# Second buffers for probabilities, row maxima and row sums in an eight-core two-layer cross-attention kernel, with newly laid instruction orders

## The chip, the cores and the metric

The kernel runs on the 8 cores of one Trainium2 chip. Each core works on 8 of the 64 batch entries and exchanges nothing with the others. The metric is device time in microseconds (us) of the slowest core. All data are float32; the operands of three products are split into a rounded high part and a low part (`fp32r`), and each product is taken as three matmuls.

## The reference, cut to what matters

Two layers, each an attention of 128 query rows over 77 context rows with 16 heads of 64, followed by an MLP of width 512. Layer 0 (rotary embedding, 4 key and value heads):

```python
h, kv = _rmsnorm(hidden_states, ln1_w), _rmsnorm(kv_states, ln1_w)
q, k, v = h @ Wq, kv @ Wk, kv @ Wv
q, k = _apply_rope(q, cos_q, sin_q), _apply_rope(k, cos_k, sin_k)
scores = einsum('bhqd,bhkd->bhqk', q, k) / sqrt(HD) + attention_mask
probs = softmax(scores)
hidden = residual + einsum('bhqk,bhkd->bhqd', probs, v) @ Wo
x = _rmsnorm(hidden, ln2_w)
out = hidden + (silu(x @ Wgate) * (x @ Wup)) @ Wdown
```

Layer 1 takes that output as its query stream. Its scores have a content term, a relative-position term (shifted by the query's row) and a segment term:

```python
ac = einsum('bqnd,bcnd->bnqc', q + content_bias, k)
bd = _rel_shift(einsum('bqnd,brnd->bnqr', q + position_bias, r), C)
ef = einsum('bqnd,snd->bnqs', q + segment_bias, segment_encoding)
probs = softmax((ac + bd + where(segment, ef1, ef0)) / sqrt(D) - NEG * mask)
ffn_in = _layernorm(einsum('bnqc,bcnd->bqnd', probs, v) @ Wo + x)
out = _layernorm(relu(ffn_in @ W1 + b1) @ W2 + b2 + ffn_in)
```

## The kernel before

There is no scheduler at run time: for each engine the program holds one straight list of calls, written out by hand as the output of an ordering, and engines meet only through counting semaphores that each call waits on and raises. A call that waits holds everything behind it on its engine. The number in brackets is the batch entry, and a second number the half or quarter of the heads.

In layer 0 a batch entry goes through these calls. TensorE does `project` (queries, three split matmuls, L85 to L87) and `project_kv` (keys and values, the same lines, into PSUM bank 2). ScalarE copies them out scaled by the row's root mean square (`evict_q`, L1100, and `evict_kv`). VectorE and GpSimd rotate (`rope_sin`, `rope_cos`, `rope`, L1595; `rope_keys`). TensorE transposes (`transpose_q`, L373; `transpose_k`, L364), ScalarE copies (`evict_qt`, L1070; `evict_k`, L1066), and TensorE forms `scores0` (L382), in two halves of eight heads. VectorE adds the mask into P (`mask`, L1552) and takes the negated row maximum into MX0 (`row_max`); ScalarE takes exponentials in place in quarters of four heads (`exps`, L1093); VectorE sums into RS0, inverts (`sums`) and multiplies P (`weigh`, L1570); TensorE transposes the probabilities (`transpose_probs`, L389), ScalarE copies them to PT (`evict_probs`, L1053), and the value product (L396), the output projection and the MLP follow. The second norm of layer 0 needs a power on GpSimd (`rstd_mlp`, L2143), then `normed` on ScalarE (L1078), a transpose (`transpose_normed0`), `evict_normed` (L1082) and `gate` (L417) and `up0` (L423). The power of the first norm is `rstd_x` (L2130).

Layer 1 runs the same softmax chain on the same P, with MX1 and RS1; there the first write of P is `add_scores` (L1714), scores plus a table T. Before it, `positions` forms relative-position products for four entries at once, which go to HBM and come back shifted by their row (BD), and GpSimd adds a table (`masked_positions`, L2171) and forms a segment table (`segments`, L2165); VectorE adds the two (`add_positions`, L1708). The table WM is made in the same way once: VectorE gathers two columns (`bias_columns`), SP stores the table, loads it back shifted (L283), and GpSimd adds to it (`mask_table`, L2155).

P, MX and RS exist once, for all entries of both layers. PSUM has eight banks: scores of the four quarters use banks 0, 1, 6 and 7, and the transposes of the probabilities the same bank of the quarter, so `scores0` of an entry stands behind the transposes of the entry before it. Bank 2 holds keys and values, then the transposed keys.

In the first part TensorE also runs `keep_busy` calls, pairs of matmuls of ones into bank 7 whose result nobody reads; they are numbered and have fixed places in the list. ScalarE's first work is to round weights and inputs to their high parts (`weight_high_q`, `weight_high_kv`, `context_high`), while VectorE forms the low parts (`weight_low_kv`, L1629) and GpSimd those of the inputs (`context_low`, L2135).

Of the kernel before, what the change touches and what calls it, by code (L numbers as in the profile page):

```python
# [12 lines left out]
ALU = mybir.AluOpType  # L13
ACT = mybir.ActivationFunctionType
# [93 lines left out]
def build(nc, d, out):  # L108
    with ExitStack() as ctx:
# [17 lines left out]
        P, PT, AT, HT = sb("P", [128, NH * C]), sb("PT", [C, NH, S]), sb("AT", [128, CC * S]), sb("HT", [128, FC, S])  # L127
# [17 lines left out]
        wq, wqs = part(P, 0, [NH * D]), parts("wq", [128, NH * D])  # L145
# [11 lines left out]
        MX0, RS0 = sb("MX0", [128, NH]), sb("RS0", [128, NH])  # L157
# [20 lines left out]
        DS, MX1, RS1 = sb("DS", [128, NH]), sb("MX1", [128, NH]), sb("RS1", [128, NH])  # L178
        P, T = (x[:, :].rearrange("p (n c) -> p n c", c=C) for x in (P, T))
# [121 lines left out]
        def _(pe):  # L301
# [84 lines left out]
            def transpose_probs(m, n, s):  # L386
                pe.wait_ge(s["p_normed"], 2 * m + n // 2 + 1)
                for slot in range(4 * n, 4 * n + 4):
                    mm = nc.tensor.transpose(ps[0:C, S_BANKS[n], (slot % 4) * S:(slot % 4 + 1) * S], P[:, slot, :], ident[:, :])  # L389
                mm.then_inc(s["pt_ready"], 1)  # L390
# [135 lines left out]
            keep_busy(8)  # L526
            keep_busy(4)
            project_kv(0)
# [7 lines left out]
            transpose_k(0)  # L536
            project_relative(1)
            keep_busy(23)
            scores0(0, 0)
            project_relative(2)  # L540
            transpose_q(0, 1)
            project_kv(1)
# [4 lines left out]
            project(1, 0)  # L547
            project_relative(3)
            project(1, 1)
# [26 lines left out]
            scores0(1, 1)  # L576
            pe.wait_ge(g["key_out"], 3)
            position_biases(0, 3)
            pe.wait_ge(a["s_masked"], 3)
            project(2, 0)  # L580
            pe.wait_ge(g["key_out"], 4)
            project_out(0, 0, a)
            project(2, 1)
            project_kv(2)
# [4 lines left out]
            project_out(0, 1, a)  # L589
            pe.wait_ge(g["w_out"], 2)  # L590
            position_biases(1, 3)
            keep_busy(22)
# [122 lines left out]
            transpose_k(6)  # L715
            transpose_q(6, 1)
            scores0(6, 0)
            project_kv(7)
# [309 lines left out]
        def _(act):  # L1028
# [60 lines left out]
            def exps(f, q, s):  # L1089
                act.wait_ge(s["s_max"], 2 * f + q // 2 + 1)  # L1090
                MX = MX0 if s is a else MX1
                for n in range(4 * q, 4 * q + 4):
                    last = nc.scalar.activation(P[:, n, :], P[:, n, :], ACT.Exp, bias=MX[:, n:n + 1])  # L1093
# [93 lines left out]
            weight_high_q(1)  # L1187
            weight_high_kv()
            context_high(0)
# [26 lines left out]
            evict_k(1)  # L1216
            split_high(2)
            context_high(1)
# [166 lines left out]
            evict_x1(6)  # L1385
            gather_queries(1, 1)
            normed(7)
# [148 lines left out]
        def _(dve):  # L1536
# [8 lines left out]
            def mask(f, k):  # L1545
# [6 lines left out]
                nc.vector.tensor_tensor(P[:, 8 * k:8 * k + 8, :].rearrange("p (u n) c -> p u n c", u=2), sc, mk,  # L1552
                                        ALU.add).then_inc(a["s_masked"], 1)

            def row_max(f, k, s):
                dve.wait_ge(s["s_masked" if s is a else "s_added"], 2 * f + k + 1)
                MX = MX0 if s is a else MX1
# [773 lines left out]
```

## Time and profile before

| | |
|---|---|
| runs shown | 297.65, 298.05, 297.94 us; median 297.94 |
| profiled execution, its own time | 297.46 us |
| span of the slowest core (core 1) | 295.6 us |
| spans of the cores | 295.0 to 295.6 us |
| instructions of a core | 6711 |
| busy: TensorE, VectorE, ScalarE, GpSimd | 275.0, 220.8, 208.0, 116.5 us |

The span is counted from the first to the last instruction of a core; the execution's own time is 1.86 us longer. PE is TensorE's matmuls, PEld its weight loads, DVE VectorE, ACT ScalarE, POOL GpSimd, SP the engine that issues most DMAs. A row of a timeline reads: start, duration, engine, line, operation, output<-inputs, sizes, and in square brackets how long the engine was idle before it and what it then waited for. "issue" stands for no wait that the profile shows. A float32 matmul of the program is two instructions in the rows.

### The profile page before, as it was taken

The numbers are of one execution on the slowest core, as the hardware profiler recorded it, in microseconds if no ns is written. First come the engines' busy times: TensorE is split into PE (matmuls) and PEld (weight loads), VectorE is DVE, ScalarE is ACT, GpSimd is POOL, SyncE is SP. The second block draws the span as 40 slices with busy tenths as digits, with TensorE's granted clock in tenths as the row PEclk, the third lists the DMA queues.
The fourth block names the chain that finished last, engine by engine and source line by source line (L and its number), as shares of the span: only waits on it lengthen the run. The fifth ranks groups of instructions, "written<-read, shape, count | busy, mean of one in ns | idle before, by whom it ended". The sixth has DMA issues, their size and how long they took to land.

```text
span 295.6 us, 6711 instructions; the slowest of 8 cores (295.0 to 295.6 us)
## 1 busy us (share of the span) xinstructions
PE 275.0 (93%) x2536; PEld 233.9 (79%) x2536; DVE 220.8 (75%) x435; ACT 208.0 (70%) x582; POOL 116.5 (39%) x115
## 2 busy tenths in 40 slices
PE   8899999899999989999889999999999899899972
PEld 8789676678788667878887987878988798788871
DVE  1897769687777969788763788686769888787934
ACT  2578888878759567775674167867788697798931
POOL 0437335272543465533003481430327563344131
PEclk9999999999999999999999999999999999999999
DMA  6999100103007400000996321266770303000000
GB/s 133 281 303 302 43 0 2 37 1 68 10 2 237 88 19 2 12 1 12 240 239 182 96 80 33 86 146 145 197 227 10 126 18 111 4 18 2 0 11 27
DMA packets 15079, 26.26 MB, mean 89 GB/s; under 512 B 5523, under 2 KB 10952, under 8 KB 14920
## 3 DMA queue, kind: packets, MB, share of 16 engines
q1 hardware_dynamic: 14528, 25.60, 31.4%
q8 instruction: 20, 0.33, 0.5%
q10 hardware_dynamic: 520, 0.24, 0.3%
q14 instruction: 11, 0.09, 0.1%
HBM read 16.54 MB, written 9.29 MB: 87 GB/s over the span
## 4 chain that ended last, share of the span: by engine, by line
PE 65%; ACT 13%; DMA 7%; DVE 7%; issue 4%; SPq 2%; POOL 1%; POOLq 0%; DVEq 0%; ACTq 0%
PE ps L389 8%; ACT P L1093 6%; PE ps L404 6%; PE ps L489 5%; PE ps L382 5%; PE ps L396 5%; PE ps L474 5%; PE ps L453 3%; PE ps L85 3%; PE ps L323 3%; DMA bd_scratch<-ev 3%; PE ps L442 2%; DMA rope_k<-in_rope_dram 2%; PE ps L87 2%; DMA BD<-bd_scratch 2%
## 5 line engine op out<-in xcount | busy, mean ns | idle before, releaser
L1093 ACT ACTIVATE P<-P,MX 128x77 f32<-128x77 f32 x256 | 68.2, 350 | 5.8 <-DVE MX L1558 5.4
L1053 ACT COPY PT<-ps 77x512 f32<-77x512 f32 x64 | 35.8, 585 | 16.0 <-PE ps L389 15.8
L389 PE MATMUL ps<-ident,P 128*77 128x128 f32 x256 | 35.9, 277 | 3.1 <-DVE P L1570 3.1
L1563 DVE TENSOR_REDUCE RS<-P 128x8 f32<-128x616 f32 x32 | 25.3, 792 | 15.1 <-ACT P L1093 14.6
L389 PEld LDWEIGHTS ps<-ident,P 128*77 128x77 f32 x256 | 28.8, 148 | 7.9 <-DVE P L1570 2.7
L404 PE MATMUL ps<-wo,AT 128*128 128x128 f32 x256 | 33.7, 277 | 0.0
L404 PEld LDWEIGHTS ps<-wo,AT 128*128 128x128 f32 x256 | 31.3, 192 | 1.7 <-issue 0.8
L1570 DVE TENSOR_TENSOR P<-P,RS 128x616 f32<-128x616 f32 x32 | 29.0, 906 | 0.7
L2171 POOL TENSOR_TENSOR BD<-BD,WM 128x1232 f32<-128x1232 f32 x8 | 20.8, 2602 | 19.3 <-DMA BD<-bd_scratch 19.3
L2111 POOL TENSOR_TENSOR T<-QE,rope_q 128x1024 f32<-128x1024 f32 x7 | 17.3, 2478 | 27.3 <-ACT QE L1100 27.3
L1558 DVE TENSOR_REDUCE MX<-P 128x8 f32<-128x616 f32 x32 | 25.3, 792 | 0.9
L2165 POOL TENSOR_TENSOR T<-segf,DS 128x1232 f32<-128x1232 f32 x8 | 19.3, 2415 | 16.1 <-DVE P L1714 10.2
L1057 ACT COPY AT<-ps 128x512 f32<-128x512 f32 x32 | 18.7, 588 | 9.6 <-PE ps L489 5.9
L2175 POOL TENSOR_TENSOR rs<-ve,halfneg 128x1 f32<-128x1 f32 x16 | 9.9, 620 | 35.4 <-DVE ve L1746 32.1
L1552 DVE TENSOR_TENSOR P<-ps,MK 128x616 f32<-128x616 f32 x16 | 12.8, 798 | 8.8 <-PE ps L382 8.8
L382 PE MATMUL ps<-KT,QT 64*128 64x77 f32 x256 | 17.7, 277 | 1.2 <-ACT QT L1070 1.0
L474 PEld LDWEIGHTS ps<-KT,QC 64*128 64x128 f32 x256 | 15.5, 187 | 4.0 <-ACT PT L1053 1.5
L474 PE MATMUL ps<-KT,QC 64*128 64x77 f32 x256 | 17.9, 279 | 0.7 <-ACT PT L1053 0.7
L382 PEld LDWEIGHTS ps<-KT,QT 64*128 64x128 f32 x256 | 15.7, 187 | 3.6 <-issue 2.0
L1714 DVE TENSOR_TENSOR P<-ps,T 128x616 f32<-128x616 f32 x16 | 12.8, 799 | 6.6 <-PE ps L474 6.4
L2143 POOL TENSOR_TENSOR rs<-ms,halfneg 128x1 f32<-128x1 f32 x8 | 4.6, 576 | 32.5 <-DVE ms L1617 32.5
L396 PE MATMUL ps<-PT,VA 77*64 77x512 f32 x64 | 16.7, 613 | 0.5 <-ACT PT L1053 0.5
(158 smaller groups left out, 640.5 us busy)
## 6 DMA issues: line engine op xcount, KB each, us to landing
bd_scratch<-ev SPq DMA_DIRECT2D x32, 216.0 KB, 3.5
BD<-bd_scratch SPq DMA_DIRECT2D x8, 848.5 KB, 5.6
w_scratch<-BD SPq DMA_DIRECT2D x1, 1648.0 KB, 8.0
wo<-in_wo_dram SPq DMA_DIRECT2D x2, 512.0 KB, 7.8
WM<-w_scratch SPq DMA_DIRECT2D x1, 616.0 KB, 6.0
P<-in_wq_dram SPq DMA_DIRECT2D x2, 256.0 KB, 4.5
ev<-in_wr_dram SPq DMA_DIRECT2D x1, 512.0 KB, 6.0
XR<-in_x_dram SPq DMA_DIRECT2D x8, 64.0 KB, 2.2
```

Source lines behind the costliest of these rows:

```text
L382: mm = nc.tensor.matmul(ps[:, S_BANKS[2 * k + u], i * C:(i + 1) * C], QT0[half(u), 4 * k + i, :], KT0[half(u), k, :], start=True, stop=True)
L389: mm = nc.tensor.transpose(ps[0:C, S_BANKS[n], (slot % 4) * S:(slot % 4 + 1) * S], P[:, slot, :], ident[:, :])
L396: mm = nc.tensor.matmul(ps[half(u), k, :], VA0[m % 2][:, 2 * k + u, :], PT[:, 8 * k + 4 * u:8 * k + 4 * u + 4, :], start=True, stop=True)
L404: mm = nc.tensor.matmul(ps[:, 5 if s is a else 4, 0:H], AT[:, c, :], (wo0 if s is a else t["wo1"])[:, c, :], start=(c == 0), stop=(c == CC ...
L474: mm = nc.tensor.matmul(ps[:, S_BANKS[2 * k + u], i * C:(i + 1) * C], QC[f % 2][half(u), 4 * k + i, :], KT1[half(u), 4 * k + i, f % KB, :] ...
L1053: nc.scalar.copy(PT[:, 4 * n:4 * n + 4, :], ps[0:C, S_BANKS[n], :].rearrange("c (n q) -> c n q", n=4)).then_inc(s["pt_out"], 1)
L1093: last = nc.scalar.activation(P[:, n, :], P[:, n, :], ACT.Exp, bias=MX[:, n:n + 1])
L1558: nc.vector.tensor_reduce(MX[:, 8 * k:8 * k + 8], P[:, 8 * k:8 * k + 8, :], AX.X, ALU.max, negate=True).then_inc(s["s_max"], 1)
L1563: nc.vector.tensor_reduce(RS[:, h], P[:, h, :], AX.X, ALU.add).then_inc(s["sum_ready"], 1)
L1570: nc.vector.tensor_tensor(P[:, h, :], P[:, h, :], bcast_last(RS[:, h], C), ALU.mult).then_inc(s["p_normed"], 1)
L2165: nc.gpsimd.tensor_tensor(T[:, :, :], bcast_mid(seg[:, :], NH), bcast_last(DS[:, :], C), ALU.mult).then_inc(e["t_seg"], 1)
L2171: nc.gpsimd.tensor_tensor(BD[f % 2][:, :, 0:C], BD[f % 2][:, :, 0:C], WM[:, :, :], ALU.add).then_inc(e["bd_masked"], 1)
```

## The change

P, MX0, RS0, MX1 and RS1 become pairs, and every reader and writer takes the buffer of its batch entry's parity. No instruction is added or dropped. The lists of the four engines are laid anew in some 25 places, with four waits changed: two waits for a copy of the keys stand ahead of `project_kv(6)` and `project_kv(7)`, the wait ahead of `project(2, 0)` goes with it, and `scores1(0, 1)` waits for a query copy in place of a segment sum.

```diff
-        P, PT, AT, HT = sb("P", [128, NH * C]), ...
+        P, PT, AT, HT = two("P", [128, NH * C]), ...
-        MX0, RS0 = sb("MX0", [128, NH]), sb("RS0", [128, NH])
+        MX0, RS0 = two("MX0", [128, NH]), two("RS0", [128, NH])
...
-                nc.vector.tensor_tensor(P[:, 8 * k:8 * k + 8, :]...
+                nc.vector.tensor_tensor(P[f % 2][:, 8 * k:8 * k + 8, :]...
...
@@ TensorE
             keep_busy(8)
+            project_kv(0)
             keep_busy(4)
-            project_kv(0)
             keep_busy(21)
...
             transpose_k(0)
+            keep_busy(23)
             project_relative(1)
-            keep_busy(23)
             scores0(0, 0)
+            project_kv(1)
             project_relative(2)
             transpose_q(0, 1)
-            project_kv(1)
             pe.wait_ge(a["qt_out"], 2)
...
             project(1, 0)
+            project(1, 1)
             project_relative(3)
-            project(1, 1)
...
             scores0(1, 1)
+            pe.wait_ge(a["s_masked"], 3)
+            project(2, 0)
             pe.wait_ge(g["key_out"], 3)
             position_biases(0, 3)
-            pe.wait_ge(a["s_masked"], 3)
-            project(2, 0)
             pe.wait_ge(g["key_out"], 4)
             project_out(0, 0, a)
+            project_kv(2)
             project(2, 1)
-            project_kv(2)
...
             project_out(0, 1, a)
+            keep_busy(22)
             pe.wait_ge(g["w_out"], 2)
             position_biases(1, 3)
-            keep_busy(22)
...
             gate(0)
+            project_kv(3)
             pe.wait_ge(a["q_out"], 7)
             transpose_probs(2, 0, a)
-            project_kv(3)
...
             transpose_probs(3, 0, a)
+            project_kv(4)
             up0(1)
             pe.wait_ge(a["q_out"], 10)
             transpose_probs(3, 1, a)
-            project_kv(4)
...
             scores0(4, 0)
+            project_kv(5)
             pe.wait_ge(e["q_out"], 2)
             transpose_normed0(2)
             scores0(4, 1)
-            project_kv(5)
...
             transpose_q(5, 0)
+            pe.wait_ge(a["kt_out"], 6)
+            project_kv(6)
             transpose_q(5, 1)
             scores0(5, 0)
-            project_kv(6)
...
             transpose_k(6)
+            pe.wait_ge(a["kt_out"], 7)
+            project_kv(7)
             transpose_q(6, 1)
             scores0(6, 0)
-            project_kv(7)
...
-            pe.wait_ge(e["ds_ready"], 2)
-            rows_out(1)
+            pe.wait_ge(e["q_out"], 14)
             scores1(0, 1)
             values(0, 0)
             down0(7)
+            rows_out(1)
@@ ScalarE
             weight_high_q(1)
+            context_high(0)
             weight_high_kv()
-            context_high(0)
...
+            weights_out()
             evict_probs(0, 0, a)
-            weights_out()
             relative_positions(2)
+            evict_k(1)
             evict_keys(0, 0, 4)
...
-            evict_k(1)
+            context_high(1)
             split_high(2)
-            context_high(1)
...
-            weight_high_v()
             evict_probs(6, 2, a)
             evict_probs(6, 3, a)
             evict_k(7)
+            weight_high_v()
...
+            normed(7)
             gather_queries(1, 1)
-            normed(7)
@@ VectorE
+            mask(0, 1)
             scaled_gate_and_up()
-            mask(0, 1)
...
-            bias_columns()
             negative_mask()
             evict_q1(0, 0, 4)
             mean_mlp(2)
+            bias_columns()
...
             attn_residual(2)
+            add_positions(4)
             statistics(0, 2)
-            add_positions(4)
@@ GpSimd
             rope_keys(5)
+            mask_table()
             rstd_mlp(3)
             rstd_x(6)
-            mask_table()
             rope_cos(6)
```

## Rows read from the trace of the kernel before

**Rows 1.** The page: busy us, share of the span, instructions; shares of the chain.

```profile
PE 275.0 (93%) x2536; PEld 233.9 (79%) x2536; DVE 220.8 (75%) x435; ACT 208.0 (70%) x582; POOL 116.5 (39%) x115
...
PE 65%; ACT 13%; DMA 7%; DVE 7%; issue 4%; SPq 2%; POOL 1%; POOLq 0%; DVEq 0%; ACTq 0%
```

**Rows 2.** Waits, whole run, core 1: total us, times, longest us.

```profile
DVE P L1552 <- PE ps L382: 8.8, 13, 1.3
...
DVE P L1714 <- PE ps L474: 6.4, 8, 2.3
...
PE ps L389 <- DVE P L1570: 3.1, 6, 1.1
```

**Rows 3.** Timeline of core 1, start: start us, us, engine, line, operation [idle before].

```profile
9.76 0.45 ACT L1045 CAST ctxT_part_high<-ctxT 128x308 fp32r<-128x308 f32 x1 [0.29 <-DMA ctxT<-in_ctxT_dram]
...
10.34 1.33 DVE L1629 SCALAR_TENSOR_TENSOR wkv_low<-AT,lns,wkv_high 128x512 fp32r<-128x512 f32 x1
...
11.82 0.43 PE L85 MATMUL ps<-wkv_low,ctxT_part_high 128*77 128x512 f32 x1 [0.88 <-DVE wkv_low L1629]
...
12.32 0.64 PEld L307 LDWEIGHTS ps<-ones 128*128 128x128 f32 x4
```

**Rows 4.** All instructions of line L1629 with this operand: ns min, median, max.

```profile
L1629 DVE SCALAR_TENSOR_TENSOR wq_low<-P,lns,wq_high x2: 743/748/752, 5.2 to 8.7; 128x512 fp32r<-128x512 f32 x2
```

**Rows 5.** Timeline of core 1, the weight load ahead of scores0(0,1).

```profile
20.73 0.52 PEld L307 LDWEIGHTS ps<-ones 128*128 128x128 f32 x4 [0.46 <-ACT QT L1070]
```

**Rows 6.** Timeline of core 1, batches 2 and 3, 59 to 67 us.

```profile
59.87 0.15 PEld L85 LDWEIGHTS ps<-wkv_low,ctxT_part_high 128*77 128x77 f32 x1
...
60.44 1.10 PEld L423 LDWEIGHTS ps<-HNT,wgu 128*128 128x128 f32 x8
...
64.31 1.51 DVE L1595 TENSOR_TENSOR T<-T,QB 128x1024 f32<-128x1024 f32 x1
...
66.64 0.42 PEld L373 LDWEIGHTS ps<-ident,T 128*128 128x128 f32 x4 [0.81 <-DVE T L1595]
```

**Rows 7.** Timeline of core 1, two matmuls that waited for ScalarE.

```profile
44.76 0.97 PE L334 MATMUL ps<-QT1b,ones 64*128 64x206 f32 x8 [0.66 <-ACT BD L1137]
...
79.11 1.08 PE L396 MATMUL ps<-PT,VA 77*64 77x512 f32 x4 [0.47 <-ACT PT L1053]
```

**Rows 8.** Timeline of core 1, GpSimd and ScalarE from 101 to 110 us.

```profile
101.72 0.55 POOL L2143 TENSOR_TENSOR rs<-ms,halfneg 128x1 f32<-128x1 f32 x1 [3.20 <-DVE ms L1617]
...
103.50 0.41 ACT L1078 ACTIVATE HN<-XP,rs 128x128 f32<-128x128 f32 x1
...
104.60 2.25 POOL L2155 TENSOR_TENSOR WM<-WM,WC 128x1232 f32<-128x1232 f32 x1 [0.59 <-DMA WM<-w_scratch]
...
106.16 1.11 ACT L1093 ACTIVATE P<-P,MX 128x77 f32<-128x77 f32 x4 [2.25 <-DVE MX L1558]
...
109.91 0.27 ACT L1082 COPY HNT<-ps 128x128 f32<-128x128 f32 x1 [0.32 <-PE ps L410]
```

**Rows 9.** Core 7: the issue of the WM load, and KB and us to landing.

```profile
96.20 0.62 SPq L283 DMA_DIRECT2D WM<-w_scratch  x1
...
WM<-w_scratch SPq DMA_DIRECT2D x1, 616.0 KB, 5.1
```

**Rows 10.** Timeline of core 1, ScalarE around 119 and 125 us.

```profile
119.58 0.29 ACT L1066 COPY KT<-ps 128x154 f32<-128x154 f32 x1 [0.18 <-PE ps L364]
...
125.71 0.69 ACT L1100 ACTIVATE QE<-ps,rstd 128x512 f32<-128x512 f32 x1 [0.15 <-PE ps L87]
```

**Rows 11.** VectorE from 218 to 228 us: core 7 (first two), core 6.

```profile
218.08 2.59 DVE L1759 SCALAR_TENSOR_TENSOR HN<-QT,rs,rows 128x128 f32<-128x128 f32 x1
...
227.68 1.42 DVE L1708 TENSOR_TENSOR T<-T,BD 128x1232 f32<-128x1232 f32 x1
...
219.54 0.35 DVE L1759 SCALAR_TENSOR_TENSOR HN<-QT,rs,rows 128x128 f32<-128x128 f32 x1
...
227.76 1.42 DVE L1708 TENSOR_TENSOR T<-T,BD 128x1232 f32<-128x1232 f32 x1
```

More of the change, by code:

```diff
@@ L124, in build @@
         w_scratch = nc.dram_tensor("w_scratch", [1, S * NH * JW + S], F32, kind="Internal").ap()
-        P, PT, AT, HT = sb("P", [128, NH * C]), sb("PT", [C, NH, S]), sb("AT", [128, CC * S]), sb("HT", [128, FC, S])
+        P, PT, AT, HT = two("P", [128, NH * C]), sb("PT", [C, NH, S]), sb("AT", [128, CC * S]), sb("HT", [128, FC, S])
         QE, QB = sb("QE", [128, NH * D]), sb("QB", [128, NH * D])
@@ L144, in build @@
         lns = sb("lns", [128, 2])
-        wq, wqs = part(P, 0, [NH * D]), parts("wq", [128, NH * D])
+        wq, wqs = part(P[0], 0, [NH * D]), parts("wq", [128, NH * D])
         wkv, wkvs = part(AT, 0, [2 * GKV * D]), parts("wkv", [128, 2 * GKV * D])
@@ L177, in build @@
         QC = two("QC", [128, CC, S])
-        DS, MX1, RS1 = sb("DS", [128, NH]), sb("MX1", [128, NH]), sb("RS1", [128, NH])
-        P, T = (x[:, :].rearrange("p (n c) -> p n c", c=C) for x in (P, T))
+        DS, MX1, RS1 = sb("DS", [128, NH]), two("MX1", [128, NH]), two("RS1", [128, NH])
+        P, T = [x[:, :].rearrange("p (n c) -> p n c", c=C) for x in P], T[:, :].rearrange("p (n c) -> p n c", c=C)
         AT = AT[:, :].rearrange("p (c q) -> p c q", c=CC)
@@ L388, in transpose_probs @@
                 for slot in range(4 * n, 4 * n + 4):
-                    mm = nc.tensor.transpose(ps[0:C, S_BANKS[n], (slot % 4) * S:(slot % 4 + 1) * S], P[:, slot, :], ident[:, :])
+                    mm = nc.tensor.transpose(ps[0:C, S_BANKS[n], (slot % 4) * S:(slot % 4 + 1) * S], P[m % 2][:, slot, :], ident[:, :])
                 mm.then_inc(s["pt_ready"], 1)
@@ L1090, in exps @@
                 act.wait_ge(s["s_max"], 2 * f + q // 2 + 1)
-                MX = MX0 if s is a else MX1
+                MX = (MX0 if s is a else MX1)[f % 2]
                 for n in range(4 * q, 4 * q + 4):
-                    last = nc.scalar.activation(P[:, n, :], P[:, n, :], ACT.Exp, bias=MX[:, n:n + 1])
+                    last = nc.scalar.activation(P[f % 2][:, n, :], P[f % 2][:, n, :], ACT.Exp, bias=MX[:, n:n + 1])
                 last.then_inc(s["p_ready"], 1)
@@ L1551, in mask @@
                 mk = MK[f % 2][:, :].unsqueeze(1).unsqueeze(1).to_broadcast([128, 2, 4, C])
-                nc.vector.tensor_tensor(P[:, 8 * k:8 * k + 8, :].rearrange("p (u n) c -> p u n c", u=2), sc, mk,
+                nc.vector.tensor_tensor(P[f % 2][:, 8 * k:8 * k + 8, :].rearrange("p (u n) c -> p u n c", u=2), sc, mk,
                                         ALU.add).then_inc(a["s_masked"], 1)
@@ L1556, in row_max @@
                 dve.wait_ge(s["s_masked" if s is a else "s_added"], 2 * f + k + 1)
-                MX = MX0 if s is a else MX1
-                nc.vector.tensor_reduce(MX[:, 8 * k:8 * k + 8], P[:, 8 * k:8 * k + 8, :], AX.X, ALU.max, negate=True).then_inc(s["s_max"], 1)
+                MX = (MX0 if s is a else MX1)[f % 2]
+                nc.vector.tensor_reduce(MX[:, 8 * k:8 * k + 8], P[f % 2][:, 8 * k:8 * k + 8, :], AX.X, ALU.max, negate=True).then_inc(s["s_max"], 1)
             def sums(f, k, s):
-                h, RS = slice(8 * k, 8 * k + 8), (RS0 if s is a else RS1)
+                h, RS = slice(8 * k, 8 * k + 8), (RS0 if s is a else RS1)[f % 2]
                 dve.wait_ge(s["p_ready"], 4 * f + 2 * k + 2)
-                nc.vector.tensor_reduce(RS[:, h], P[:, h, :], AX.X, ALU.add).then_inc(s["sum_ready"], 1)
+                nc.vector.tensor_reduce(RS[:, h], P[f % 2][:, h, :], AX.X, ALU.add).then_inc(s["sum_ready"], 1)
                 dve.wait_ge(s["sum_ready"], 2 * f + k + 1)
@@ L1567, in weigh @@
             def weigh(f, k, s):
-                h, RS = slice(8 * k, 8 * k + 8), (RS0 if s is a else RS1)
+                h, RS = slice(8 * k, 8 * k + 8), (RS0 if s is a else RS1)[f % 2]
                 dve.wait_ge(s["sum_inv"], 2 * f + k + 1)
-                nc.vector.tensor_tensor(P[:, h, :], P[:, h, :], bcast_last(RS[:, h], C), ALU.mult).then_inc(s["p_normed"], 1)
+                nc.vector.tensor_tensor(P[f % 2][:, h, :], P[f % 2][:, h, :], bcast_last(RS[:, h], C), ALU.mult).then_inc(s["p_normed"], 1)
             def rope_sin(f):
@@ L1713, in add_scores @@
                 b0 = S_BANKS[2 * k]
-                nc.vector.tensor_tensor(P[:, 8 * k:8 * k + 8, :].rearrange("p (u n) c -> p u n c", u=2),
+                nc.vector.tensor_tensor(P[f % 2][:, 8 * k:8 * k + 8, :].rearrange("p (u n) c -> p u n c", u=2),
                                         ps[:, b0:b0 + 2, 0:4 * C].rearrange("p u (n c) -> p u n c", c=C),
```

## The prediction

> **What bounds the kernel now.** I read the page first. In the chain that ended last TensorE holds 65% of the span, and TensorE is busy for 275.0 of 295.6 us [rows 1]. It has some 20 us of waiting in all, so an order can only gain where one of these waits lies, and costs where it opens a new one. The list of waits says where: the longest in total is transposes of probabilities waiting for the VectorE multiply, 3.1 us in six waits, the longest of them 1.1 [rows 2]. The same list shows what the second buffers could free. Probabilities are written first by two instructions, the mask add and the score add, and both wait for TensorE's scores, 8.8 and 6.4 us [rows 2]; no row waits for an old buffer to be read. Scores of a batch stand on TensorE behind the transposes that read the old probabilities of the same heads, as they share PSUM banks, so the read is over whenever the next write can start. The second buffers alone are therefore worth 0, and cost 0 (no instruction is added). What is left is the moved instructions, read in the timeline of the slowest core, core 1, one by one; core 7, the earliest, serves as the other end.
>
> **The change part by part.** Times are of the profiled execution: span 295.6, its own time 297.46, which is 0.48 under the median of 297.94. Terms are for core 1.
>
> *Start.* ScalarE now rounds the context before the key weights. The context lands just ahead of 9.76 and takes until 10.21; the key weights, 0.72 long, stood ahead of it in idle time and now follow, until 10.93 [rows 3]. Their low part on VectorE then starts at 10.95 instead of 10.34. It took 1.33 beside GpSimd's context split, against 0.75 for its like alone [rows 3, 4], and most of that split is past when it now starts: it ends near 11.8, against 11.67, so +0.15. TensorE stood idle 0.88 there [rows 3]; keep_busy(4) was ahead of that wait and now comes after it, where TensorE runs without a gap up to the first scores: one keep_busy, from 12.32 to the next weight load at 12.88, +0.56 [rows 3]. Sum +0.7. On a core where TensorE never waits here it is 0; at most 1.3, both moves with nothing hidden (0.72 and 0.56).
>
> *project_kv(1)* moves from behind transpose_q(0,1) to ahead of it. Before, it lay in the wait for the query copy, of which 0.46 was still left, until 20.73 [rows 5]. Now the transposes, their copy, a keep_busy and the second scores are later by its length, 0.57, the time between a like one at 59.87 and what follows it at 60.44 [rows 6]. +0.57 on every core. The gate-and-up scaling moves behind mask(0,1) and delays exps(0,2) some 0.35 more; the second transposes of batch 0 stand behind a segment product and keep_busy calls on TensorE, which cover it. 0.
>
> *project_kv(3)* moves into the 1.1 us in which TensorE waited for the first probabilities of batch 2 [rows 2]: -0.57. The next gate is the rope of batch 3, done at 65.82, and its transposes started at 66.64, with the 0.81 between filled by matmuls that were under way, so they can come 0.57 earlier [rows 6].
>
> *Moves that cancel, 0 together, from -0.3 to +0.4.* With project(2,0) first and project_kv(2) ahead of project(2,1), the second query copy is some 0.3 later, as it waits for TensorE; keep_busy(22) now fills the 0.66 wait behind it [rows 7]. The wait of 0.47 that project_kv(4) would fill is for two ScalarE copies that run back to back behind the exponentials [rows 7]; it shortens no copy. project_kv(5) delays mask(4,1) by 0.25 and project(5,0) by nothing. weight_high_v leaves one stretch in which ScalarE waits for TensorE for another. rows_out(1), context_high(1), evict_k(1), weights_out, bias_columns, normed(7) and add_positions(4) only change places with neighbours that nobody waits for; each is under 0.2.
>
> *mask_table on GpSimd* moves ahead of rstd_mlp(3) and rstd_x(6). rstd_mlp(3) ran at 101.72; mask_table waits for the WM transfer and starts at 104.60 for 2.25 [rows 8]. Behind it, rstd_mlp(3) starts about 107.1 (with the 0.25 above, as SP issues the store behind a mask load that waits for mask(4,1)), ends 107.7, and ScalarE's normed(3) ends at 108.15 instead of 103.91. Queued behind normed(3) on ScalarE is exps(5,0), which was ready at 106.16: 2.0 later [rows 8]. Four exponentials, two query copies and four more exponentials lead from there to evict_normed(3), which had 0.32 to spare, and so to gate(3) on TensorE [rows 8]: +1.7. VectorE and TensorE follow by the same amount up to batch 6. project_kv(6), which moves scores0(5,0) by 0.4, lies inside this wait. Where the transfer lands decides the term: on core 1 just ahead of 104.60, on core 7 5.1 us after its issue at 96.20, so at 101.3, where the term is 0 [rows 8, 9]. Bounds 0 and 2.0; I take 1.7, since the slowest core sets the time.
>
> *project_kv(7)* now waits for the copy of the keys, done at 119.87; the second query transposes, which TensorE did meanwhile, come after it [rows 10]. TensorE idles from about 119.4 to 119.9: +0.5. The query copy at 125.71 waited for TensorE already, so the delay passes on [rows 10]. Bounds 0 and 1.0, the delay of scores0(6,0) itself.
>
> Sum: 0.7 + 0.57 - 0.57 + 0 + 1.7 + 0.5 = **+2.9**. Against the profiled execution 300.4, against the median **300.8**.
>
> **The rivals.** *The transfer lands in time.* If WM is there by about 102.8 on the slow cores, the mask_table term falls to 0; for it speaks core 7, against it that core 1 lands 1.8 us too late [rows 8, 9]. The sum is then +1.2: 299.1.
>
> *Other collisions.* Core 7 is 1.46 us ahead of core 6 at 218 to 219.5 and 0.08 at 227.7: it needs 9.60 from the normalisation to add_positions(4), core 6 8.22, since on core 7 a normalisation of 0.35 took 2.59 beside a GpSimd instruction [rows 11]. A shift by 3 us redraws which of them meet. If the late cores get core 7's fate, +1.4: 302.2. The Trainium skill (SBUF — State Buffer, "SBUF: two separate sides") says that a VectorE instruction with two SBUF inputs and a GpSimd instruction that reads SBUF exclude each other for a whole instruction. By that rule such a meeting costs up to a whole GpSimd instruction or nothing; the trace agrees, with 2.59 for 0.35.
>
> *TensorE's queue alone counts* (not slower). If the other engines have slack behind TensorE, each move counts by what it does to TensorE's waits: 0.57 filled in the 1.1, 0.47, 0.56 of the 0.66, and some 0.4 around 105, together -2.0, against 0.56 + 0.57 + 0.5 = +1.6: -0.4, 297.5 [rows 2, 3, 6, 7]. For it speaks TensorE's 65% of the chain and ScalarE's idle 2.25 ahead of exps(5,0) [rows 1, 8]; against it that normed(3) then is 4.2 late. It decides if normed(3) ends before exps(5,0) is ready at 106.16.
>
> **How the numbers follow.** Forecast +2.9: 0.61. Transfer in time: 0.17. Collisions: 0.11. TensorE alone: 0.11. The range goes from 299.0, just under the transfer rival, to 302.5, the collisions and the upper end of the small moves; what is left out is the last rival and some of the first. A measurement of this kernel can tell about 0.2%, 0.6 us, from no change: faster 0.06 and same 0.06 come from the last rival and the lower tail of the first, slower 0.88.
>
> **What would show it.** In the changed profile mask_table must stand ahead of the two GpSimd powers with idle time for WM before it, normed(3) on ScalarE must wait for GpSimd, and gate(3) must start about 2.5 us later on core 1 than before (0.8 brought along); scores0(0,1) must be 1.2 later, the first transposes of batch 2 as well, the second ones only 0.7, and a TensorE wait of 0.5 must lie ahead of project_kv(7). The prediction is wrong if normed(3) finds its power ready, if the shift of 1.2 at 21.4 has gone by 57, or if the stretch from 150 to the end changes its length by over 1 us.

## The result, and the profile after

The changed kernel takes 304.7 us in the median of four runs (301.8 to 305.7), the kernel before 298.0 on the same chip. The ratio, by which all times below are compared, is 1.021 with a 95% interval of 1.016 to 1.026, so some 6.2 us slower, give or take 1.5. Forecast were 300.8, that is +2.9, with a range of 299.0 to 302.5. The direction was right, the size less than half of what was measured, and the runs of the changed kernel differ by 4 us among themselves, those of the kernel before by 0.5. The profiled execution is the quickest of the four, 301.8, so its rows show the lower end of the loss. Executions in a second, slower state, which either kernel shows at times, are left out of every ratio.

The view of cores shows first what a look at one core hides (span, mean granted clock of TensorE). Before, all eight ended at 295.0 to 295.6:

```profile
core 0: 299.3 us, clock 0.992
core 1: 296.3 us, clock 0.998
core 2: 296.4 us, clock 0.995
core 3: 300.0 us, clock 0.990
core 4: 298.4 us, clock 0.994
core 5: 296.0 us, clock 0.994
core 6: 296.5 us, clock 0.996
core 7: 297.8 us, clock 0.996
```

Cores 1, 2, 5 and 6 end 0.7 to 1.2 us later than before; cores 0, 3, 4 and 7 lost 2.8 to 4.4, and the slowest sets the time. A milestone that every core passes, the starts of VectorE's mask adds (L1554) and score adds (L1716), tells where. The table is worked out from the timeline: how much later than before each stretch ended, us, by core.

```
stretch                            core 1  core 4  core 3  core 0  core 7
start to first mask                  0.16    0.62    1.03    1.22    1.66
first to second mask (to 23)         0.65    0.65    0.66    0.66    0.66
second to third mask (to 37)        -0.05    1.49    3.04   -0.07   -0.05
third to fifth mask (to 55)          0.77    0.77    0.78    0.78    0.78
fifth to seventh mask (to 71)       -0.69   -0.68   -0.69   -0.70   -0.69
seventh to twelfth mask (to 108)     0.63    0.60    0.59    0.62    0.62
twelfth to fourteenth (to 127)       0.31    0.31    0.31    2.20    1.39
fourteenth mask to last score add   -1.10   -0.43   -1.24   -0.61   -1.55
sum                                  0.68    3.32    4.48    4.10    2.82
```

Most lines are the same on every core: they come from the orders. Two lines are not, and they hold the large numbers. (The first line is the start of a core, which moves by over 1 us from one execution to the next; the last holds the meetings of VectorE and GpSimd that set the cores apart before as well [rows 11].)

**The first place, 26 to 34 us.** Timeline rows of core 3, then of core 1 (start us, us, engine, line, operation, [idle before <- releaser]): GpSimd's last step of the key rope (L2128) and its query rope (L2113), VectorE's multiply of batch 0's first probabilities (L1572, "weigh" below), and TensorE's transposes of them with the filler behind.

```profile
26.73 0.72 POOL L2128 TENSOR_TENSOR KA<-KA,KR 77x256 f32<-77x256 f32 x1
26.76 3.65 DVE L1572 TENSOR_TENSOR P<-P,RS 128x616 f32<-128x616 f32 x1
27.41 2.34 POOL L2113 TENSOR_TENSOR T<-QE,rope_q 128x1024 f32<-128x1024 f32 x1
30.55 1.19 PE L389 MATMUL ps<-ident,P 128*77 128x128 f32 x8 [1.34 <-DVE P L1572]
31.54 1.91 PE L307 MATMUL ps<-ones 128*128 128x128 f32 x8
```

```profile
26.30 1.40 POOL L2128 TENSOR_TENSOR KA<-KA,KR 77x256 f32<-77x256 f32 x1
26.33 0.79 DVE L1572 TENSOR_TENSOR P<-P,RS 128x616 f32<-128x616 f32 x1
27.66 2.34 POOL L2113 TENSOR_TENSOR T<-QE,rope_q 128x1024 f32<-128x1024 f32 x1
28.62 1.04 PE L389 MATMUL ps<-ident,P 128*77 128x128 f32 x8
29.49 1.06 PE L307 MATMUL ps<-ones 128*128 128x128 f32 x8
```

Read the two starts. On both cores VectorE's weigh is 0.03 us behind GpSimd's step. On core 1 VectorE goes first: 0.79, and GpSimd's 0.72 becomes 1.40. On core 3 GpSimd goes first, its next instruction follows at once, and the weigh waits for both: 3.65. Core 4 has the 3.65 too, the other six 0.79. TensorE then waits 1.34 on core 3, nothing on core 1. Before, the weigh led by 0.42 to 0.43 on all eight cores, so there was nothing to decide; the same two calls on core 1 of the kernel before, whose lines have other numbers:

```profile
24.85 1.00 DVE L1570 TENSOR_TENSOR P<-P,RS 128x616 f32<-128x616 f32 x1
25.27 1.16 POOL L2126 TENSOR_TENSOR KA<-KA,KR 77x256 f32<-77x256 f32 x1
```

Behind the wait core 3 and core 4 differ. Stretches of core 3, then of core 4 (busy us and count of PE, PEld, DVE, ACT, POOL; the granted clock as a share of 2.4 GHz; DMA):

```profile
27.00:30.00 3.00, 2.21 (x19) 2.02 (x19) 3.00 (x1) 2.05 (x9) 2.75 (x2) 1.00 0.86 211
30.00:33.00 3.00, 2.44 (x15) 2.48 (x16) 2.93 (x6) 1.23 (x3) 0.00 (x0) 0.73 0.22 66
33.00:36.00 3.00, 3.00 (x19) 2.70 (x19) 2.90 (x7) 1.74 (x5) 0.00 (x0) 0.70 0.00 0
```

```profile
27.00:30.00 3.00, 2.02 (x18) 1.83 (x17) 3.00 (x1) 1.86 (x9) 2.56 (x2) 1.00 0.75 253
30.00:33.00 3.00, 2.63 (x23) 2.66 (x24) 2.93 (x6) 1.73 (x6) 0.00 (x0) 1.00 0.03 10
33.00:36.00 3.00, 3.00 (x19) 1.38 (x18) 2.90 (x7) 2.99 (x8) 0.42 (x2) 1.00 0.02 5
```

The same stall, 2.21 and 2.02 busy of 3.00; then core 3 has 0.73 and 0.70, that is, half of these stretches and more at 1.2 GHz, and core 4 stays at 2.4 GHz. Eight matmul records of the filler take 1.91 on core 3, 1.06 on core 1. The table has the price: the collision costs 1.49 (core 4), and the fall of the clock behind it another 1.55 (core 3). In the profiled execution of the kernel before no core shows a granted clock under 0.99 before 285 us.

**The second place, 104 to 117 us.** Rows of core 1, then of core 0: the mask table (L2157) and the inverse root (L2145) on GpSimd, normed(3) and, on core 1, the exponentials behind it on ScalarE (L1080, L1095), gate(3) on TensorE (L417).

```profile
104.54 2.25 POOL L2157 TENSOR_TENSOR WM<-WM,WC 128x1232 f32<-128x1232 f32 x1 [4.88 <-DMA WM<-w_scratch]
106.75 0.55 POOL L2145 TENSOR_TENSOR rs<-ms,halfneg 128x1 f32<-128x1 f32 x1
107.33 0.40 ACT L1080 ACTIVATE HN<-XP,rs 128x128 f32<-128x128 f32 x1 [1.62 <-POOL rs L2145]
107.92 1.11 ACT L1095 ACTIVATE P<-P,MX 128x77 f32<-128x77 f32 x4 [0.19 <-DVE MX L1560]
111.38 1.16 PE L417 MATMUL ps<-HNT,wgu 128*128 128x128 f32 x8 [0.61 <-ACT HNT L1084]
```

```profile
106.05 2.25 POOL L2157 TENSOR_TENSOR WM<-WM,WC 128x1232 f32<-128x1232 f32 x1 [5.42 <-DMA WM<-w_scratch]
108.83 0.40 ACT L1080 ACTIVATE HN<-XP,rs 128x128 f32<-128x128 f32 x1 [2.16 <-POOL rs L2145]
111.40 0.33 PE L410 MATMUL ps<-ident,HN 128*128 128x128 f32 x1 [0.78 <-DVE QT1a L1697]
112.58 1.16 PE L417 MATMUL ps<-HNT,wgu 128*128 128x128 f32 x8 [0.85 <-ACT HNT L1084]
113.57 1.85 PE L423 MATMUL ps<-HNT,wgu 128*128 128x128 f32 x8
111.00:114.00 3.00, 1.75 (x12) 1.56 (x13) 1.87 (x4) 3.00 (x13) 2.55 (x2) 0.94 0.11 28
114.00:117.00 3.00, 3.00 (x16) 3.00 (x16) 2.83 (x6) 1.01 (x4) 0.77 (x1) 0.50 0.00 0
```

This is what was forecast: the table ahead of the roots with idle time for the transfer, normed(3) waiting for GpSimd (0.65 to 2.99 by core; before, it waited for none [rows 8]). But on core 1 it costs nothing that is seen: gate(3) waits 0.61, and 0.62 there when the table is moved back (third experiment). The exponentials of batch 5 behind normed(3) waited for VectorE until 107.92, as their mask add came 1.77 later than before, and normed(3) was done at 107.73: it held up nothing. On core 0 it costs 0.24 more, on core 7 1.1. Core 0 lost 1.89 more than core 1 in this stretch, the rest of it, some 1.6, by the clock: after two waits of 0.78 and 0.85 (0.78 and 0.35 in the kernel before) it is 0.50 throughout 114 to 117, and up0(3) takes 1.85 instead of 1.06.

### The profile page after: what moved, and what is told of

Same layout as the page of the kernel before. It is cut to its first block, busy times and chain, and to the rows that moved or that the text cites. A ratio compares the mean times of both kernels' runs of the same rounds, so it can differ in the third digit from the quotient of the medians.

```text
span 300.0 us, 6712 instructions; the slowest of 8 cores (296.0 to 300.0 us)
## 1 busy us (share of the span) xinstructions
PE 278.0 (93%) x2536; PEld 236.5 (79%) x2536; DVE 221.4 (74%) x435; ACT 207.6 (69%) x582; POOL 116.7 (39%) x115
## 4 chain that ended last, share of the span: by engine, by line
PE 70%; ACT 12%; DVE 9%; DMA 3%; issue 3%; SPq 1%; POOL 0%; POOLq 0%; DVEq 0%; ACTq 0%
PE ps L389 9%; PE ps L404 7%; ACT P L1095 6%; PE ps L396 5%; PE ps L489 5%; PE ps L474 5%; PE ps L382 4%; PE ps L442 4%; PE ps L453 3%; PE ps L323 3%; DVE P L1572 3%; PE ps L85 3%; DMA ctxT<-in_ctxT_dram 2%; PE ps L417 2%; PE ps L373 2%
## 5 line engine op out<-in xcount | busy, mean ns | idle before, releaser
L1095 ACT ACTIVATE P<-P,MX 128x77 f32<-128x77 f32 x256 | 68.2, 350 | 4.9 <-DVE MX L1560 4.6
L1572 DVE TENSOR_TENSOR P<-P,RS 128x616 f32<-128x616 f32 x32 | 29.7, 928 | 0.7
L2113 POOL TENSOR_TENSOR T<-QE,rope_q 128x1024 f32<-128x1024 f32 x7 | 17.4, 2479 | 30.1 <-ACT QE L1102 30.1
L1554 DVE TENSOR_TENSOR P<-ps,MK 128x616 f32<-128x616 f32 x16 | 12.8, 798 | 10.2 <-PE ps L382 10.1
L307 PE MATMUL ps<-ones 128*128 128x128 f32 x104 | 17.4, 328 | 2.1 <-DVE ones L1545 1.4
L307 PEld LDWEIGHTS ps<-ones 128*128 128x128 f32 x104 | 16.4, 240 | 2.6 <-DVE ones L1545 1.4
L1716 DVE TENSOR_TENSOR P<-ps,T 128x616 f32<-128x616 f32 x16 | 12.8, 799 | 6.8 <-PE ps L474 6.7
```

The lines of the kernel that those rows point to most:

```text
L307: nc.tensor.matmul(ps[:, 7, 0:128], ones[:, :], ones[:, :], start=True, stop=True)
L1095: last = nc.scalar.activation(P[f % 2][:, n, :], P[f % 2][:, n, :], ACT.Exp, bias=MX[:, n:n + 1])
L1572: nc.vector.tensor_tensor(P[f % 2][:, h, :], P[f % 2][:, h, :], bcast_last(RS[:, h], C), ALU.mult).then_inc(s["p_normed"], 1)
```

## The experiments

Ratios are to the kernel before, run in turns on the same chip, with 95% intervals; us are the ratio times 298. Theory A, formed on these rows: two collisions, made by VectorE's swap and GpSimd's mask table, each with a loss of TensorE's clock behind it on some cores, make most of the loss. Rival B: TensorE's own reorderings do. Rival C: the mask table alone.

**1. VectorE's swap undone** in the changed kernel:

```diff
-            mask(0, 1)
             scaled_gate_and_up()
+            mask(0, 1)
```

> The changed kernel with VectorE's one early swap undone: the gate scaling (L1660) again ahead of the mask of batch 0's second half (L1554). Theory A (two collisions, each with a loss of TensorE's clock behind it on some cores): the weigh of batch 0's first half (L1572, near 26.5) no longer meets GpSimd's query rope (L2113) at the same moment; it takes 0.8 to 1.1 on every core instead of 3.65 on two, the granted clock is 1.00 on all cores from 20 to 60, and the time falls by 1 to 3 us, to 301.5 to 303.5; the stall behind the mask table near 110 stays. Rival B (TensorE's own reorderings cost it all): the time stays at 304 to 306. Rival C (the two collisions are a small part; mask table alone): within 0.7 us of the changed kernel.

Ratio 1.017 (1.015 to 1.020), +5.2 us. The mechanism came as expected: the weigh leads GpSimd by 0.25 to 0.28 and takes 0.83 to 0.86 on all cores, and no clock falls before 110. The time fell by only 1.0, at the edge of what was expected and not clear of the changed kernel's own interval, since in the profile three cores, 1, 2 and 5, now lose their clock at the second place. Core 2 (gate(3) waited 1.96 there; it then took 2.07 instead of 1.16):

```profile
111.00:114.00 3.00, 0.41 (x2) 0.22 (x2) 0.82 (x2) 3.00 (x11) 1.20 (x1) 0.90 0.10 28
114.00:117.00 3.00, 3.00 (x15) 3.00 (x16) 2.76 (x6) 2.47 (x9) 2.12 (x2) 0.53 0.02 5
```

**2. The mask table moved back** in the changed kernel:

```diff
-            mask_table()
             rstd_mlp(3)
             rstd_x(6)
+            mask_table()
```

> The changed kernel with the mask table (L2157) again behind the two inverse roots of mlp 3 and batch 6. Theory A: normed(3) on ScalarE finds its factor ready, TensorE's wait ahead of gate(3) falls from 0.61 to 1.70 us to 0.4 or less on every core, the granted clock is 1.00 on all cores from 100 to 130; the early collision on VectorE near 27 stays on some cores, so the time falls by only 1 to 3 us, to 301.5 to 303.5. Rival B (TensorE's reorderings): 304 to 306. Rival C (mask table alone): 298.5 to 299.5.

1.019 (1.015 to 1.022), +5.6. normed(3) finds its factor ready on all cores, and no clock falls from 100 to 130. Three cores (1, 4, 7) have a weigh of 3.65, and two of these the fall; core 1 is at 1.2 GHz the longest, some 7 us:

```profile
27.03 3.66 DVE L1572 TENSOR_TENSOR P<-P,RS 128x616 f32<-128x616 f32 x1
30.00:33.00 3.00, 2.17 (x10) 2.20 (x11) 2.93 (x6) 1.02 (x3) 0.03 (x1) 0.50 0.25 71
33.00:36.00 3.00, 3.00 (x16) 3.00 (x15) 2.90 (x7) 1.29 (x4) 0.00 (x0) 0.50 0.01 3
36.00:39.00 3.00, 3.00 (x16) 1.43 (x14) 0.60 (x2) 2.24 (x6) 0.23 (x1) 0.88 0.03 8
```

Core 4 lost its clock at 153 to 159 besides, in the round trip of the scores through memory. The time, 303.6, is just above the 301.5 to 303.5 expected, and not clear of the changed kernel's either: taking one collision away hardly helps while the other is left. One more miss: gate(3) still waits 0.60 to 0.64 on every core, where 0.4 or less was expected; so that much of its wait is not the table's.

**3. Both moved back.**

> The changed kernel with both of these moves undone. Theory A: every core as the undisturbed ones, +0.3 to +1.2 us on the kernel before, so 298.0 to 299.2, with the spread of the runs back under 0.6 us and the granted clock of every core above 0.993. Rival B: 303 to 306, with falls of the clock left on some cores.

1.009 (1.006 to 1.011), +2.5. All eight cores end at 296.5 to 298.7, none with a clock under 0.99 before 285. So the two moves together hold 3.7 of the 6.2, while one alone gives back 1.0 and the other 0.6: the slowest of eight cores sets the time, and either collision is enough to make one slow. The time is 1.3 above the range that was expected, so the orders that are left cost more than the +0.7 of core 1 had shown. The spread under 0.6 was missed too: one of the five runs took 302.4, with one core at a mean clock of 0.984.

**4. TensorE's order of before** in the changed kernel (all its moves undone, those of the other engines kept):

```diff
+            keep_busy(4)
             project_kv(0)
-            keep_busy(4)
...
-            project_kv(7)
             transpose_q(6, 1)
             scores0(6, 0)
+            project_kv(7)
```

> The changed kernel with all of TensorE's reorderings undone, and those of ScalarE, VectorE and GpSimd kept. Theory A: the two collisions come from VectorE's and GpSimd's lists, so at least the stall behind the mask table is left on most cores (wait of normed(3) on GpSimd over 1 us) and the time is 299.5 to 304, with runs that differ by over 1 us. Rival B: 297.5 to 298.7, with a spread as in the kernel before.

1.008 (1.005 to 1.010), +2.3. normed(3) waits 2.46 to 4.32 on all cores, and cores 1, 2, 6 and 7 show falls at 111 to 117. The weigh ties with GpSimd again, 0.01 to 0.02 behind, yet VectorE went first on all eight. Rival B falls as the whole cause: with none of TensorE's moves the loss is still 2.3. But it is a good part of it: undoing TensorE's moves gives back 3.9, as much as undoing both collisions (3.7). The two do not add up, since the moves cost some 2 by themselves (1.6 in the lines of the table that all cores share, 0.4 ahead of the first mask), and in this profile the early collision did not come about without them. Rival C falls with runs 1 to 3.

**5. The second buffers alone**, every order as before:

```diff
-        MX0, RS0 = sb("MX0", [128, NH]), sb("RS0", [128, NH])
+        MX0, RS0 = two("MX0", [128, NH]), two("RS0", [128, NH])
...
-                MX = MX0 if s is a else MX1
+                MX = (MX0 if s is a else MX1)[f % 2]
```

> The kernel before with the second buffers alone (probabilities, maxima and sums used in turns), every order as before. No instruction or wait is added or removed, so all theories give no change: within 0.4 us of the kernel before, no fall of TensorE's clock before 285. If it is slower by over 0.6 us, the buffers' places in memory cost something that no theory has.

0.999 (0.997 to 1.002): nothing, as predicted. One miss: in the profiled execution one core, 6, lost its clock behind a wait of 1.82 at 147 (0.64, 0.50 and 0.73 in three stretches of 3 us), with orders that are those of before. So this round trip can cost a core its clock without any of the moves. The kernel before is not free of such losses either: of its 31 executions beside runs 5 to 8, four took 299.9 to 300.8, each with one core at a mean clock of 0.984 to 0.986; at which place is not known.

**6. Batch 3's projection alone**, on top of the buffers:

```diff
             gate(0)
+            project_kv(3)
             pe.wait_ge(a["q_out"], 7)
             transpose_probs(2, 0, a)
-            project_kv(3)
```

> The kernel before with the second buffers and one move: the key and value projection of batch 3 ahead of batch 2's first transposes (66 to 71 on the time line). Its term in the sum was -0.57, and the runs so far show -0.70 at the mask of batch 3. If that gain is on the path to the end: 0.4 to 0.8 us faster than the kernel before. Rival: it is taken back by the DMA round trip of the scores near 150 to 172, or by a collision near 220, and nothing is left (within 0.3 us).

0.9966 (0.9942 to 0.9991): 1.0 us faster, a little more than the 0.4 to 0.8 expected, and faster than both kernels. Core 1 started as in the kernel before (first mask at 18.84 in both), so its row can be laid beside the one in [rows 6], where it is 66.64: the query transposes of batch 3.

```profile
65.96 0.66 PE L373 MATMUL ps<-ident,T 128*128 128x128 f32 x4
```

0.68 earlier, against -0.57 in the sum.

**7. TensorE's early moves undone** as well, on top of run 3:

```diff
+            keep_busy(4)
             project_kv(0)
-            keep_busy(4)
...
-            project_kv(1)
             project_relative(2)
             transpose_q(0, 1)
+            project_kv(1)
...
-            project_kv(2)
             project(2, 1)
+            project_kv(2)
```

> The changed kernel with the two colliding moves undone (as in the third run) and, besides, TensorE's moves before 50 us undone (two fillers at the start, batch 1's and 2's key and value projections, the projections of batches 1 and 2, and the filler ahead of the position biases). Theory A says that what was left at 300.7 is made of these: +0.65 at the second mask, +1.06 at the fourth weigh, and the later start; so 298.0 to 299.2. Rival: the later moves of batches 4 to 7 (about +1) hold the rest, and the time stays at 300 or more.

1.0026 (0.9991 to 1.0061), +0.8, as theory A expected; run 3 had +2.5, so the moves before 50 us cost some 1.7. The traces agree: 0.37 ahead of the first mask, 0.65 at the second and 0.77 by the fifth (table) are all gone here. Core 0 lost its clock at 27 in this profile, and core 4 at 148, in the round trip, behind a wait of 1.24. The 0.77 begins at one row of the changed kernel, core 1, the second query copy of batch 2, which waits for TensorE behind project_kv(2):

```profile
43.05 0.69 ACT L1102 ACTIVATE QE<-ps,rstd 128x512 f32<-128x512 f32 x1 [1.63 <-PE ps L87]
```

Before, it began at 41.24 after a wait of 0.57. Less the 0.75 brought along, it is 1.06 late, of which project_kv(2) itself takes 0.78 (41.37 to 42.15); the exponentials stand behind it. The sum had 0.3 here, and let it cancel.

**8. The stall kept, the clock held.** The kernel of run 1 with ten matmuls of 128x128 on ones (fill(n) issues 2n) in the two waits ahead of gate(3). They go to the PSUM bank that gate(3) writes next, and nothing reads them:

```diff
+            fill(2)
             pe.wait_ge(e["q_out"], 4)
             transpose_normed0(3)
+            fill(3)
             gate(3)
```

> The changed kernel without the VectorE swap (the first run, 303.8 median), with ten matmuls of 128x128 on ones put into TensorE's two waits ahead of gate(3) near 110: four ahead of the transpose, six behind it. They compute nothing that is read. The wait on the mask table stays as it is (normed(3) waits 1.6 us or more on GpSimd). If the stall alone costs the time, it stays at 303.3 or more (the fillers cannot make a wait shorter). If the fall of the granted clock behind the stall costs a good part (theory A: some 3.4 us at 1.2 GHz on the slowest core, which is up to 1.7 us lost), no core falls from 1.00 between 105 and 125 and the time is 301 to 302.5.

1.009 (1.006 to 1.012), +2.7, against +5.2 in run 1 and below the 301 to 302.5 expected. normed(3) still waits 1.38 to 3.44 on GpSimd; what changed is that no core's clock falls. Core 5: the waiting, the fillers (L311), what is left of the wait, and the stretches.

```profile
109.14 0.40 ACT L1086 ACTIVATE HN<-XP,rs 128x128 f32<-128x128 f32 x1 [3.44 <-POOL rs L2151]
109.48 1.06 PE L311 MATMUL ps<-ones 128*128 128x128 f32 x8
110.59 1.50 PE L311 MATMUL ps<-ones 128*128 128x128 f32 x12
112.88 1.16 PE L421 MATMUL ps<-HNT,wgu 128*128 128x128 f32 x8 [0.79 <-ACT HNT L1090]
111.00:114.00 3.00, 2.21 (x20) 2.02 (x20) 1.22 (x3) 3.00 (x13) 2.24 (x1) 1.00 0.02 6
114.00:117.00 3.00, 3.00 (x30) 3.00 (x29) 2.83 (x5) 2.02 (x7) 1.09 (x2) 1.00 0.00 0
```

Core 5 of run 1 had nearly the same wait (3.85) and 0.81 and 0.62 in the two stretches behind it. Work that computes nothing won 2.4 us. Moving the table back instead, which takes the wait away too, wins 2.7 (run 3 against run 1). So the clock, not the wait, was the larger part of this collision's price, and this is the run that tells the two apart.

**9. The mask table alone**, on the kernel of run 5:

```diff
+            mask_table()
             rstd_mlp(3)
             rstd_x(6)
-            mask_table()
```

> The kernel before with the second buffers and one move: the mask table (L2155) ahead of the two inverse roots on GpSimd. My sum gave this move +1.7 on one core. Theory A: on every core normed(3) waits 1.6 us or more for its factor, TensorE waits over 0.6 us ahead of gate(3), on one or more cores the granted clock falls to 1.2 GHz behind that wait, and the time is 299.8 to 301.8 (2 to 4 us slower): more than the stall of a typical core, because the slowest of eight sets the time. Rival: without the other moves the stall is swallowed; within 0.5 us of the kernel before.

1.007 (1.0035 to 1.0105), +2.1, as theory A has it. normed(3) waits 2.52 to 4.06 on every core, and TensorE over 0.6 ahead of gate(3) on six of eight, where all were expected. By the twelfth to the fourteenth mask the stall by itself costs 0 to 1.2 by core; cores 0 and 5, whose clock falls, lose 2.6 in all. Core 2 lost its clock as well, but at 148, in the round trip. Cores 0 and 7, the wait ahead of gate(3) and the stretch behind it:

```profile
111.44 2.07 PE L417 MATMUL ps<-HNT,wgu 128*128 128x128 f32 x8 [1.36 <-ACT HNT L1082]
111.00:114.00 3.00, 2.56 (x12) 2.56 (x13) 2.56 (x4) 2.85 (x11) 2.64 (x2) 0.58 0.02 5
```

```profile
111.77 1.16 PE L417 MATMUL ps<-HNT,wgu 128*128 128x128 f32 x8 [1.55 <-ACT HNT L1082]
111.00:114.00 3.00, 2.23 (x20) 2.23 (x21) 2.23 (x4) 3.00 (x13) 2.97 (x2) 1.00 0.02 5
```

Core 7 waited longer, 1.55 to 1.36, and kept its clock; core 0 got 0.58. So a wait of this kind can be followed by a fall or not, and which differs from core to core.

**10. The early tie alone:** VectorE's swap and batch 1's projection, on the kernel of run 5.

```diff
+            mask(0, 1)
             scaled_gate_and_up()
-            mask(0, 1)
...
+            project_kv(1)
             project_relative(2)
             transpose_q(0, 1)
-            project_kv(1)
```

> The kernel before with the second buffers and two moves: VectorE's mask of batch 0's second half ahead of the gate scaling, and TensorE's key and value projection of batch 1 ahead of the position matmuls and the transposes. Theory A says that these two together make the tie of VectorE's weigh with GpSimd's query rope near 26: it takes 3.65 us on some cores (not on all), the granted clock falls on some of these, and the time is 300 to 304. Rival: the tie needs the other moves at the start as well; then weigh takes 0.8 to 1.1 everywhere and the time is 298.2 to 299.0, by batch 1's projection alone.

1.0012 (0.9995 to 1.0028), +0.4: the rival's case, theory A missed. The tie is there, 0.01 to 0.02, but VectorE went first on all eight:

```profile
26.45 1.39 POOL L2126 TENSOR_TENSOR KA<-KA,KR 77x256 f32<-77x256 f32 x1
26.47 0.79 DVE L1570 TENSOR_TENSOR P<-P,RS 128x616 f32<-128x616 f32 x1
```

With the swap in and TensorE's order of before or nearly (runs 4 and 10), GpSimd went first on 0 of 16 cores; with the changed order (the changed kernel and run 2), where VectorE is 0.02 to 0.03 behind, on 5 of 16. The swap makes the tie (without it the lead is at least 0.25 in every run). That other early moves tip it is suggested by 0 against 5 of 16, not proved; which of them was not tried.

**11. A candidate:** run 6 with four moves behind 130 us.

```diff
+            normed(7)
             gather_queries(1, 1)
-            normed(7)
...
-            pe.wait_ge(e["ds_ready"], 2)
-            rows_out(1)
+            pe.wait_ge(e["q_out"], 14)
             scores1(0, 1)
             values(0, 0)
             down0(7)
+            rows_out(1)
...
+            add_positions(4)
             statistics(0, 2)
-            add_positions(4)
...
-            weight_high_v()
             evict_probs(6, 2, a)
             evict_probs(6, 3, a)
             evict_k(7)
+            weight_high_v()
```

> The candidate: the second buffers, batch 3's key and value projection early, and the moves behind 130 us (normed(7) early and the value weights late on ScalarE, positions of batch 4 early on VectorE, the rows of part 1 after down 7 on TensorE). Their part behind 130 in the runs so far is -0.1 to -0.4. If it reaches the end: 0.6 to 1.2 us faster than the kernel before. If the round trip of the scores through memory or the port near 220 gives it back: as the kernel with batch 3's projection alone, 0.5 to 0.9 faster.

0.9969 (0.9952 to 0.9986): 0.9 faster, as run 6. Of the late moves nothing reaches the end that can be told.

## Why the prediction was wrong, step by step

The sum had the mask table at +1.7, VectorE's swap at 0 and all other orders at +1.2. Run 3, which has those other orders alone, measured +2.5; the table and the swap hold the remaining 3.7. So both parts were too small, the second by more.

*The buffers, 0:* right (run 5).

*Start, +0.7:* keep_busy(4) cost 0.37 between project_kv(0) and the first mask (7.05 before, 7.42 after, medians of the eight cores) where 0.56 was summed. What the swap on ScalarE cost can't be told on core 1: project_kv(0) came 0.24 earlier, but the context had landed 0.84 earlier. The low part still ran beside GpSimd's split and took 1.40, not the 0.85 or so expected. The start of a core itself differs by more than this from one execution to the next.

*project_kv(1), +0.57:* +0.66 from first to second mask on every core. *project_kv(3), -0.57:* -0.69 here, -0.68 in run 6. *project_kv(7), +0.5:* TensorE waits 0.38 ahead of it, and the stretch costs 0.31. These three were read from the right rows.

*Moves that cancel, 0:* not so. project_kv(2) ahead of project(2,1) delays the second query copy by 1.06, not 0.3; some 0.8 of it stays. Another 0.6 comes between the seventh and the twelfth mask on every core: on core 1 the masks of batch 4 come 0.29 later behind project_kv(4), put at 0, and a further 0.40 behind project_kv(5), put at 0.25. It is there in run 7 as well, and gone in run 4. That makes +1.4 where 0 was summed.

*The gate-and-up scaling behind the mask, 0:* **the step that failed.** It was costed on one chain only, TensorE's cover for the later exponentials. What the move did was delay VectorE's weigh by 0.67 and GpSimd's rope by only 0.37 (the changed kernel against run 1, counted from the first mask): the lead of 0.42, which the other early moves had cut to 0.25 to 0.28, was gone. With the table moved back the swap is the difference between run 2 and run 3, 3.1 us. That VectorE and GpSimd would block each other anew was the rival "other collisions", but at 218 to 228, where it was already seen, and at 1.4. The distance to the next GpSimd instruction was never read.

*mask_table, +1.7:* each link came (idle for the transfer, normed(3) behind GpSimd), and by itself it costs 0 to 1.2 by core instead of 1.7. On core 1 gate(3) is 1.15 later than before, not 2.5. That was not the rival "transfer in time": the table started at 104.54, with 104.60 before. The step that missed is exps(5,0), costed as ready at 106.16 and waiting for normed(3); with TensorE's moves it was ready only at 107.92, and normed(3) had ended.

*TensorE's clock, no term:* **the second failure, and at the second place the larger sum.** All matmuls were costed at the durations of the rows of before, which all stand at 2.4 GHz. A new wait was priced at its length; the changed kernel's cores 0 and 3 paid 1.6 and 1.55 on top, and run 8 won back 2.4 us by holding the clock alone. Taking one core as the case also failed: with eight cores each drawing whether it loses, the sum of one core is the floor. Of the marks named beforehand, the stretch from 150 to the end did change by over 1 us on some cores (core 3 won 1.4 in the meeting of VectorE and GpSimd near 221), which the text had set as a sign of being wrong. The sign could not tell: with the buffers alone (run 5) cores 3, 5 and 7 won 1.4 at the same meeting, with every order as before.

The Trainium skill (SBUF — State Buffer, "Who interferes with whom") says that issue order decides which of VectorE and GpSimd blocks, and that the second waits for the whole instruction. The trace agrees that one of the two waits for the other: on core 1 GpSimd's 0.72 becomes 1.40, on core 3 the weigh's 0.79 becomes 3.65. On the order it can't tell at this distance: by the profile's starts GpSimd is 0.02 to 0.03 ahead on all eight cores, and VectorE went first on six. On the length the measurement goes further: the weigh waited for two GpSimd instructions, to the end of L2113 at 29.75, and had its own 0.66 after that.

What stays open: which early move tips the tie, why one core of two with like waits loses its clock, and what the runs at 304 to 306 lost beyond the profiled one, as they left only spans and mean clocks. Their slow cores stand at 0.982 to 0.987, the others at 0.99 or more; a mean of 0.983 to 0.985 was profiled on cores whose clock was low for some 7 us (run 2, core 1; run 5, core 6), so falls twice as long, or in two places, are likely but not shown.

## What to carry to other kernels

Before moving an instruction, read its distance to the nearest instruction of every engine that was seen to block it (here VectorE and GpSimd each other): a move that is hidden on its own chain can still spend a lead of 0.4 us that keeps two engines apart. Price a new wait on TensorE at its length and once more at the matmuls behind it at the lower clock, and look at all cores, since the slowest of eight draws of that kind is the time. Where a wait can't be avoided, fillers in it can be worth nearly as much as removing it (2.4 of 2.7 here), and a bundle of reorderings is best taken apart: here one move, alone with the buffers, beats both kernels.

## What the runs showed of the hardware

A blocked VectorE instruction did not get its turn between two GpSimd instructions that follow each other: 3.65 for 0.79, on all 5 cores (of 16) on which GpSimd went first. TensorE's clock fell to 1.2 GHz behind single waits of 1.34 us (core 3, 30 to 36) and 1.24 (run 7, core 4, at 148), though not always: core 0 of the kernel before waited 1.36 at 145 and kept its clock. It also fell in run 7 on one core at 27 with no wait at all, behind 16 matmuls of two columns that took 1.84 us, which the other cores passed with their clock kept. It stayed low for some 3 to 7 us, at a cost of 1.5 to 1.6 us where a fall of 3 us could be read. With ten matmuls that compute nothing in the waits it fell on none of the eight cores of the profiled execution (run 8), against three without them (run 1).
